# Involution stage of a vision tower: tap weights made by rows on chip, image rows loaded once, vertical shifts by products with shift matrices

**Profile.** One profiled execution on the slowest core, in us unless ns is written; L12 is line 12 of the kernel. 1 busy time (PEld: TensorE's weight loads), 2 busy tenths in 40 slices (PEclk: granted clock), 3 DMA queues, 4 the chain that ended last, 5 costly groups with the idle time before them and its releaser, 6 DMA issues. The chain is left out here.

```text
span 2877.8 us, 36460 instructions
## 1 busy us (share of the span) xinstructions
PE 2493.7 (87%) x14102; PEld 954.9 (33%) x14102; DVE 1842.1 (64%) x3015; ACT 1281.2 (45%) x1488; POOL 970.0 (34%) x748
## 2 busy tenths in 40 slices
PE   7027999999999978999795899999999998869998
PEld 0013333333333323333264443333233332233332
DVE  1966555555555536666665668999888884048887
ACT  3022333333333335555333566666666666733332
POOL 1934777767777760000034981000000000110000
PEclk9998999999999988999896899999999999969999
DMA  7000000000000010000000000000000000010000
GB/s 123 6 17 1 1 1 1 1 1 1 1 1 1 1 29 1 1 1 1 11 1 9 2 1 1 1 1 1 1 1 1 1 1 2 1 31 4 8 8 12
DMA packets 36879, 20.67 MB, mean 7 GB/s; under 512 B 31796, under 2 KB 35640, under 8 KB 36255
## 3 DMA queue, kind: packets, MB, share of 16 engines
q1 hardware_dynamic: 36708, 18.36, 3.3%
HBM read 15.65 MB, written 2.49 MB: 6 GB/s over the span
## 5 line engine op out<-in xcount | busy, mean ns | idle before, releaser
L1159 DVE TENSOR_REDUCE at_mx<-at_max_ps 128x1 f32<-128x512 f32 (+3 forms) x1152 | 669.9, 639 | 142.7 <-PE at_max_ps L1011 89.6
L1088 ACT ACTIVATE at_probs<-at_exp_ps 128x1024 f32<-128x1024 f32 (+3 forms) x576 | 523.8, 951 | 267.9 <-PE at_exp_ps L1033 208.1
L610 POOL TENSOR_TENSOR at_total<-at_total,at_probs 128x1024 f32<-128x1024 f32 x224 | 528.4, 2359 | 182.8 <-ACT at_probs L571 163.5
L657 DVE CUSTOM_DVE_ANT_0 at_with_bias<-at_max_ps,at_spread 128x1024 bf16<-128x1024 f32 x256 | 313.2, 1224 | 312.5 <-PE at_max_ps L488 312.1
L571 ACT ACTIVATE at_probs<-at_exp_ps 128x1024 f32<-128x1024 f32 x256 | 262.2, 1024 | 518.2 <-PE at_exp_ps L517 511.1
L1011 PE MATMUL at_max_ps<-at_KT,at_QT 96*128 96x512 bf16 (+3 forms) x1152 | 369.7, 370 | 5.6 <-DVE at_mx L1159 4.9
L1033 PE MATMUL at_exp_ps<-at_QT,at_KT 99*128 99x512 bf16 (+3 forms) x1152 | 332.4, 366 | 8.5 <-ACT at_probs L1088 5.0
L1423 PE MATMUL moe_up<-XT,moe_w 64*128 64x512 f32 x1280 | 333.5, 636 | 2.3 <-DVE moe_hidden L1559 1.9
L1566 DVE TENSOR_TENSOR moe_hidden<-moe_hidden,moe_gate_ps 128x1024 f32<-128x1024 f32 (+1 forms) x152 | 253.3, 1666 | 112.1 <-ACT moe_hidden L1504 101.6
L1048 PE MATMUL at_o_ps<-at_probs,at_V 128*32 128x512 f32 (+3 forms) x2304 | 290.4, 576 | 11.9 <-ACT at_probs L1088 11.8
L1131 POOL TENSOR_TENSOR at_heads<-at_heads,at_rec 128x1024 f32<-128x1024 f32 x16 | 30.4, 1901 | 744.9 <-DVE at_rec L1177 744.7
(11 more groups left out here) (272 smaller groups left out, 2912.3 us busy)
## 6 DMA issues: line engine op xcount, KB each, us to landing
x_rows<-x_rows_dram SPq DMA_DIRECT2D x8, 504.0 KB
x_chan<-x_chan_dram SPq DMA_DIRECT2D x2, 1024.0 KB, 9.8
x_rows<-x_rows_dram SPq DMA_DIRECT2D x4, 512.0 KB
out_dram<-U SPq DMA_DIRECT2D x16, 128.0 KB, 1.8
moe_w<-moe_w_dram SPq DMA_DIRECT2D x3, 576.0 KB
moe_w<-moe_w_dram SPq DMA_DIRECT2D x2, 704.0 KB
at_QT<-at_nm_turned SPq DMA_DIRECT2D x48, 4.0 KB
tap_weights_tok<-wd_scratch SPq DMA_DIRECT2D x4, 144.0 KB, 3.1
```

Of the source, the lines that this page charges most:

```text
L610: pool.tensor_tensor(block_sum, block_sum, probs[:, n % PROBS, :, :], ALU.add).then_inc(total_step, 1)
L657: dve.tensor_tensor_reduce(with_bias[:, :], max_ps[:, :, :].rearrange("p a q -> p (a q)"), spread[:, start:start + 1024], 1.0, LOWEST, ALU ...
L1088: act.activation(probs[:, units % PROBS, :, c0:QB], exp_ps[slot % 2][:, :, c0:QB], ACT.Exp, scale=HD ** -0.5).then_inc(slot_done, 1)
L1159: dve.tensor_reduce(mx[:, n % 2, h * SUB + s, c:c + 1], max_ps[maxes % MAX_BUFS][:, 0:keys], AX.X, ALU.max).then_inc(max_read, 1)
```

**Timings so far.**

| what | value |
|---|---|
| time, median of 3 runs | 2874.15 us (2873.45 to 2877.22) |
| time of the profiled execution | 2879.59 us |
| its span in the profile | 2877.8 us |
| busy: PE / VectorE / ScalarE / GpSimd | 2493.7 / 1842.1 / 1281.2 / 970.0 us |
| weight matmuls of the involution on PE (both lines) | 59.8 us busy, the first at 14.2 us |
| idle of VectorE before its first tap | 57.9 us |
| busy from 80 to 160 us: VectorE / GpSimd / PE | 79.5 / 79.0 / 0.0 us |
| busy from 220 to 240 us (next stage): VectorE / GpSimd | 18.2 / 13.6 us |
| DMA share from 40 to 60 us | 0.97 |

**Task.**

```python
b, c, h, w = x.shape                                     # 2, 64, 64, 64, float32
y = jnp.einsum('oc,bchw->bohw', conv1_w, x) + conv1_b[None, :, None, None]     # 64 -> 16
y = (y - bn_mean) * (bn_gamma * rsqrt(bn_var + BN_EPS)) + bn_beta
y = jax.nn.relu(y)
wdyn = jnp.einsum('ok,bkhw->bohw', conv2_w, y) + conv2_b[None, :, None, None]  # 16 -> 9
patches = _unfold(x)                                     # 3 x 3 shifts, zero padding
out = jnp.einsum('bckhw,bkhw->bchw', patches, wdyn)
return out.reshape(b, h * w, c)
```

**Change tried.** It replaces the whole stage. Both images go through one block-diagonal matmul for conv1 (8 of 512 columns on 128 partitions). conv2 is turned round: for each of the 64 image columns, the bottleneck of 128 image rows (33 x 128, held twice, once for each partition half) is the stationary operand and the 33 x 18 weights stream, so that the tap weights come out in PSUM with an image row to a partition. The bias is a 33rd row of ones. ScalarE copies them into SBUF. Two matmuls with shift matrices write the upper and lower taps' weights, shifted by one partition, into PSUM. The image is loaded once, in eight pieces of 8 channel pairs. For each piece VectorE forms the products of the six upper and lower taps and GpSimd those of the middle three; every operation of VectorE there has at most one input in SBUF, the others in PSUM. Part of the sums are left out of both engines: five matmuls with shift matrices add five partial sums in PSUM and move the upper and lower ones back by a partition. ScalarE copies the result into H. The part of the diff that is new code, with the removed lines (shown above) as "...":

```diff
@@ -57,137 +57,157 @@
 def involution_stage(nc, t, H):
...
+    ROWS = 8
+    CH = T // ROWS
+    CONV = B * N // B // QB
+    COLS = QB // S
+    PAIR = 2 * COLS
+    WIDE = B * 3
     with ExitStack() as ctx:
...
+        sb = lambda n, s, d=F32: ctx.enter_context(nc.sbuf_tensor("inv_" + n, s, d))
+        ps = lambda n: ctx.enter_context(nc.psum_tensor("inv_" + n, [P, QB], F32))
+        sem = stage_semaphores(nc, ctx, "inv_")
+        x = sb("rows", [P, CH, ROWS, S + 2])
+        xc = sb("chan", [B * C, S, S])
+        w1, w2 = sb("conv1", [B * C, B * CR]), sb("conv2", [B * CR + 1, 3 * WIDE])
+        shifts = sb("shifts", [P, 3, P])
+        bn = sb("bn", [B * CR, 8])
+        y = sb("bottleneck", [B * CR + 1, S, 2, S])
+        taps = sb("taps", [P, 3 * WIDE, S])
+        v_sum, v_last, v_all = sb("v_sum", [P, 2, QB]), sb("v_last", [P, 2, QB]), sb("v_all", [P, 2, QB])
+        g_sum, g_last, g_tmp = sb("g_sum", [P, 2, QB]), sb("g_last", [P, 2, QB]), sb("g_tmp", [P, QB])
+        v_tmp = sb("v_tmp", [P, 2, QB])
+        y_ps, wt_ps = [ps(f"y_ps{i}") for i in range(2)], [ps(f"wt_ps{i}") for i in range(2)]
+        tap_ps, acc_ps = [ps(f"tap_ps{i}") for i in range(2)], [ps(f"acc_ps{i}") for i in range(2)]
+        bn_in, w1_in, w2_in, shifts_in = sem("bn_in"), sem("w1_in"), sem("w2_in"), sem("shifts_in")
+        chan_in, rows_in = [sem(f"chan_in{i}") for i in range(CONV // 2)], [sem(f"rows_in{i}") for i in range(CH)]
+        ones_ready, bn_ready = sem("ones_ready"), sem("bn_ready")
+        y_mm, y_ready, wt_mm, taps_ready, taps_shifted = (
+            sem("y_mm"), sem("y_ready"), sem("wt_mm"), sem("taps_ready"), sem("taps_shifted"))
+        v_step, g_step = sem("v_step"), sem("g_step")
+        v_sum_ready, v_last_ready, v_all_ready = sem("v_sum_ready"), sem("v_last_ready"), sem("v_all_ready")
+        g_sum_ready, g_last_ready = sem("g_sum_ready"), sem("g_last_ready")
+        v_sum_mm, v_last_mm, v_all_mm, g_sum_mm, g_last_mm = (
+            sem("v_sum_mm"), sem("v_last_mm"), sem("v_all_mm"), sem("g_sum_mm"), sem("g_last_mm"))
+        copied = sem("copied")
+        grid = lambda a: a.rearrange("p (t w) -> p t w", t=ROWS)
+        image = lambda q: q // (CH // B)
         with nc.Block() as block:
             @block.sync
             def _(sp):
...
+                sp.dma_start(w1[:, :], t["conv1T"]).then_inc(w1_in, 16)
+                for i in range(CONV // 2):
+                    sp.dma_start(xc[:, i * PAIR:(i + 1) * PAIR, :],
+                                 t["x_chan"][:, i * PAIR:(i + 1) * PAIR, :]).then_inc(chan_in[i], 16)
+                    if i == 0:
+                        sp.dma_start(bn[:, 0:5], t["bn"]).then_inc(bn_in, 16)
+                        sp.dma_start(w2[:, :], t["conv2T"]).then_inc(w2_in, 16)
+                sp.dma_start(shifts[:, :, :], t["shifts"]).then_inc(shifts_in, 16)
+                for q in range(CH):
+                    sp.dma_start(x[:, q, :, :], t["x_rows"][:, q, :, :]).then_inc(rows_in[q], 16)
             @block.tensor
             def _(pe):
...
+                pe.wait_ge(w1_in, 16)
+                for n in range(CONV + 1):
+                    if n < CONV:
+                        if n % 2 == 0:
+                            pe.wait_ge(chan_in[n // 2], 16)
                         if n >= 2:
                             pe.wait_ge(y_ready, n - 1)
...
+                        pe.matmul(y_ps[n % 2][0:B * CR, :], w1[:, :],
+                                  xc[:, n * COLS:(n + 1) * COLS, :].rearrange("c w h -> c (w h)"),
                                   start=True, stop=True).then_inc(y_mm, 1)
                     if n:
                         m = n - 1
...
+                        if m == 0:
+                            pe.wait_ge(w2_in, 16)
+                            pe.wait_ge(ones_ready, 2)
                         pe.wait_ge(y_ready, m + 1)
...
+                        if m % 2 == 0 and m >= 4:
+                            pe.wait_ge(taps_ready, m // 2 - 1)
+                        for i in range(COLS):
+                            a = (m % 2) * COLS + i
+                            mm = pe.matmul(wt_ps[m // 2 % 2][:, a * 3 * WIDE:(a + 1) * 3 * WIDE],
+                                           y[:, m * COLS + i, :, :].rearrange("c a h -> c (a h)"), w2[:, :],
+                                           start=True, stop=True)
+                        if m % 2 == 1:
+                            mm.then_inc(wt_mm, 1)
+                pe.wait_ge(shifts_in, 16)
+                pe.wait_ge(taps_ready, CONV // 2)
+                for a in range(2):
+                    pe.matmul(tap_ps[a][:, 0:WIDE * S], shifts[:, 2 - 2 * a, :],
+                              taps[:, 2 * a * WIDE:(2 * a + 1) * WIDE, :].rearrange("p k w -> p (k w)"),
+                              start=True, stop=True).then_inc(taps_shifted, 1)
+                for q in range(CH):
+                    k = q % 2
+                    if q >= 2:
+                        pe.wait_ge(copied, q - 1)
+                    acc = acc_ps[k][:, :]
+                    pe.wait_ge(v_sum_ready, q + 1)
+                    pe.matmul(acc, shifts[:, 0, :], v_sum[:, k, :], start=True, stop=False).then_inc(v_sum_mm, 1)
+                    pe.wait_ge(v_last_ready, q + 1)
+                    pe.matmul(acc, shifts[:, 0, :], v_last[:, k, :], start=False, stop=False).then_inc(v_last_mm, 1)
+                    pe.wait_ge(g_sum_ready, q + 1)
+                    pe.matmul(acc, shifts[:, 1, :], g_sum[:, k, :], start=False, stop=False).then_inc(g_sum_mm, 1)
+                    pe.wait_ge(g_last_ready, q + 1)
+                    pe.matmul(acc, shifts[:, 1, :], g_last[:, k, :], start=False, stop=False).then_inc(g_last_mm, 1)
+                    pe.wait_ge(v_all_ready, q + 1)
+                    pe.matmul(acc, shifts[:, 2, :], v_all[:, k, :], start=False, stop=True).then_inc(v_all_mm, 1)
             @block.scalar
             def _(act):
                 act.wait_ge(bn_ready, 1)
                 act.activation(bn[:, 6:7], bn[:, 5:6], ACT.Sqrt).then_inc(bn_ready, 1)
                 act.wait_ge(bn_ready, 5)
...
+                for n in range(CONV + 2):
+                    if n < CONV:
                         act.wait_ge(y_mm, n + 1)
...
+                        src = y_ps[n % 2][0:B * CR, :].rearrange("c (w h) -> c w h", h=S).unsqueeze(2)
+                        act.activation(y[0:B * CR, n * COLS:(n + 1) * COLS, :, :],
+                                       src.broadcast_to([B * CR, COLS, 2, S]), ACT.Relu, bias=bn[:, 7:8],
                                        scale=bn[:, 6:7]).then_inc(y_ready, 1)
...
+                    if n >= 2 and n % 2 == 1:
+                        m = n // 2 - 1
+                        act.wait_ge(wt_mm, m + 1)
+                        src = wt_ps[m % 2][:, 0:PAIR * 3 * WIDE].rearrange("p (w k) -> p k w", k=3 * WIDE)
+                        act.activation(taps[:, :, m * PAIR:(m + 1) * PAIR], src, ACT.Copy).then_inc(taps_ready, 1)
+                for q in range(CH):
+                    act.wait_ge(v_all_mm, q + 1)
+                    act.activation(H[:, q * ROWS:(q + 1) * ROWS, :], grid(acc_ps[q % 2][:, :]),
+                                   ACT.Copy).then_inc(copied, 1)
             @block.gpsimd
             def _(pool):
...
+                pool.memset(y[B * CR:B * CR + 1, S // 2:S, :, :], 1.0).then_inc(ones_ready, 1)
+                pool.wait_ge(taps_ready, CONV // 2)
+                n = 0
+                for q in range(CH):
+                    k = q % 2
+                    tap = lambda j: taps[:, WIDE + 3 * image(q) + j:WIDE + 3 * image(q) + j + 1, :].broadcast_to([P, ROWS, S])
+                    src = lambda j: x[:, q, :, j:j + S]
+                    pool.wait_ge(rows_in[q], 16)
+                    if q >= 2:
+                        pool.wait_ge(g_sum_mm, q - 1)
+                    pool.tensor_tensor(grid(g_sum[:, k, :]), src(0), tap(0), ALU.mult).then_inc(g_step, 1)
+                    if q:
+                        pool.wait_ge(g_sum_ready, q)
+                    pool.tensor_tensor(grid(g_tmp[:, :]), src(1), tap(1), ALU.mult).then_inc(g_step, 1)
+                    if q >= 2:
+                        pool.wait_ge(g_last_mm, q - 1)
+                    pool.tensor_tensor(grid(g_last[:, k, :]), src(2), tap(2), ALU.mult).then_inc(g_last_ready, 1)
+                    n += 2
+                    pool.wait_ge(g_step, n)
+                    pool.tensor_tensor(g_sum[:, k, :], g_sum[:, k, :], g_tmp[:, :], ALU.add).then_inc(g_sum_ready, 1)
             @block.vector
             def _(dve):
...
+                dve.memset(y[B * CR:B * CR + 1, 0:S // 2, :, :], 1.0).then_inc(ones_ready, 1)
+                dve.wait_ge(bn_in, 16)
                 dve.tensor_scalar(bn[:, 5:6], bn[:, 4:5], 1e-5, None, ALU.add).then_inc(bn_ready, 1)
                 dve.wait_ge(bn_ready, 2)
                 dve.reciprocal(bn[:, 5:6], bn[:, 6:7]).then_inc(bn_ready, 1)
@@ -197,7 +217,39 @@
```

(102 more changed lines are left out.)

**Effect.** Faster: a run takes 2.3% less time than it did.

| what | before | after |
|---|---|---|
| median | 2875.68 us (2873.45 to 2880.05, 4 runs) | 2809.18 us (2806.79 to 2817.57, 4 runs) |
| ratio | | 0.9772, 95% interval 0.9747 to 0.9797 |
| time and span of the profiled execution | 2879.59 and 2877.8 us | 2807.28 and 2805.5 us |
| first tap on VectorE | 67.7 us | 52.0 us |
| last write of H | 163.6 us | 100.6 us |

The kernel is 66.5 us faster at the median. The stage itself ends 63.0 us earlier: its taps start 15.7 us earlier, and their loop is 47.3 us shorter.

What follows compares the result with a forecast made beforehand. VectorE was to set the tap loop's pace, with GpSimd and PE hidden: taps from 57 us, plus 49 and 2, end the stage at 108, 55 us earlier, shaded to 52. Predicted 2822 us, range 2808 to 2848.

Steps and rivals of the forecast that it cites:

- That VectorE with at most one input in SBUF isn't held up by GpSimd: New tap loop: VectorE has at most one SBUF input, so no hold-up; its 512-element operations take about 0.65 us.
- Length of the loop, 49 us for VectorE and 2 for the last matmul and copy: Tap loop: 72 VectorE operations at about 0.65 us with small gaps make 49 us; last matmul and copy add 2.
- That GpSimd and the matmuls hide behind VectorE, if the clock rises: Tap loop: GpSimd's 38 us and PE's 35 us stay hidden at 2.4 GHz; at 1.2 GHz PE needs 72, kernel 2844.
- Start of the taps at 57 us: Before the loop: weights start near 12 us, conv1 14, small conv2 matmuls 22 to 32, copy and two shift matmuls 4.
- The 3 us taken off the gain for more semaphores and unseen gaps: Whole kernel: the gain of 55 us was shaded to 52 for more semaphores and unseen gaps.
- A gain of 52 us: Whole kernel: stage end at 108 us, 55 less than before, shaded to 52; kernel 2822 us, chance of faster 0.97.
- That a barrier passes the saved time on: End of the involution: only this stretch changes, and a barrier passes every microsecond saved or lost to the kernel's end.
- The strongest way to slower: Involution: small matmuls take 55 us, taps from 85, exclusive loop 85; stage ends at 172, kernel 2883; chance of slower 0.02.

**Why the prediction was right, and where it was short.**

The forecast was 2822 us, a gain of 52; the kernel took 2809.2, a gain of 66.5, at the fast end of the stated range of 2808 to 2848.

The main cause: in the old tap loop VectorE and GpSimd kept each other waiting at nearly every operation, because both inputs of every VectorE operation lay in SBUF. The new loop gives VectorE at most one input in SBUF, and the two engines run side by side. With VectorE's tap weights and partial results kept in SBUF again and the work unchanged, the new loop grew from 48.6 to 77.5 us and the kernel from 2809.2 to 2843.4 us (3.5 us of that are a later start of the loop). This is the largest part of the 63.0 us by which the stage ends earlier:

| part | us | from |
|---|---|---|
| weights ready earlier | 15.7 | first tap at 67.7 and 52.0 us; 14.0 with the new weights before the old loop |
| VectorE's inputs in PSUM | 28.9 | loop 77.5 without it, 48.6 with it |
| sums on TensorE, in a loop with exclusion | 13.1 | loop 90.6 with the sums on the two engines, 77.5 without |
| not taken apart | 5.3 | the old loop's 95.9 less 90.6 |

The four terms make 63.0 us. They depend on the order in which they are taken: without exclusion the sums are worth 6.8 us. Taken at the other end, the old loop without GpSimd's share needs 54.3 us on VectorE in place of 94.5.

The first term isn't all the price of the trip through HBM. In the kernel before, ScalarE had finished the first image's weights at 46.5 us, but SyncE issued their write to HBM only at 56.9 us, behind the six loads of the second image that stand ahead of the write in the program:

```profile
34.36 22.46 SPq L107 DMA_DIRECT2D x_rows<-x_rows_dram  x6
45.81 0.68 ACT L154 ACTIVATE tap_weights<-wd_ps,conv_bias 9x512 f32<-9x512 f32 x1 [1.03 <-PE wd_ps L136]
56.87 3.55 SPq L113 DMA_DIRECT2D wd_scratch<-tap_weights  x1
```

So 10.4 of the 21.2 us between the finished weights and the first tap went by before the write was issued. No run moved the write ahead of those loads; how much of the 15.7 us that alone would have given is open.

- **That VectorE with at most one input in SBUF isn't held up by GpSimd: right.** Its operations took 0.68 to 0.70 us each beside a busy GpSimd. With only the weights moved to SBUF the multiplications took 0.80 to 1.42 us in the mean: 1.66 us beside GpSimd's operations, 0.70 while GpSimd waited. The Trainium skill, "SBUF — State Buffer", section "Who interferes with whom", states the same: a VectorE instruction with two SBUF inputs contends with a GpSimd instruction that reads SBUF, and one with at most one SBUF input, outside the two-port modes, does not. These runs agree on both halves: multiplications with weights in SBUF and GpSimd's operations came one of each every 1.58 us, while additions of the same run with one input in PSUM stayed at 0.68 us.
- **Length of the loop, 49 us for VectorE and 2 for the last matmul and copy: right.** It was 46.5 and 2.1. An operation lasts 0.69 us in the profile but the next starts after 0.60; the small gaps between dependent operations bring it to 0.65 us for each of the 72, so the 0.65 taken for an operation already held the gaps that were added to it.
- **That GpSimd and the matmuls hide behind VectorE, if the clock rises: right.** TensorE's granted clock was 0.50 from 20 to 60 us, with TensorE busy on the small weight matmuls and then on the first shift matmuls, and 0.98 to 1.00 from 60 to 100 us; a shift matmul cost 0.86 us start to start at 2.4 GHz against 1.71 at 1.2 GHz. Only matmuls of the loop's first piece ran at the lower level.
- **Start of the taps at 57 us: 5 us too late.** This was the mis-sized term. The first load landed at 8.7 us and not at 12; the rest was near: 14.2 us for conv1 (14), 26.5 for the small matmuls (22 to 32), 3.5 from the last of them to the first tap (4). About 3 us of the early start hang on a faster stretch of these matmuls, at 11 to 18 us, that three other profiles of the same weight code don't show: there the taps start at 55.2 to 55.5 us. With this and the shorter loop the stage ended at 100.6 and not at 108 us.
- **The 3 us taken off the gain for more semaphores and unseen gaps: wrong.** No such cost appeared. From the last write of H to the norm's first operation it takes 0.9 us in both kernels.
- **A gain of 52 us: the sign and the mechanism right, the size short by 14.** The measured gain is 66.5 us, of which 63.0 lie in the stage. The 14.5 us short are 7.4 for the stage's earlier end (100.6 and not 108), 0.6 for the old one's later end (163.6 and not 163), the 3 taken off, and 3.5 outside the stage, which are within the interval of the ratio (58 to 73 us). Behind the stage all eight profiled kernels have the same work, and it took from 2704.0 to 2713.3 us; before and after happen to be at the two ends, 9.3 us apart. In the profiled pair 5.2 us of this are in the first attention (norm to expert stage 930.3 and 925.1 us). No cause in the change was found for it.
- **That a barrier passes the saved time on: right.** The versions with a part of the change undone, too, moved the end of the kernel by what they moved the stage, within that spread of 9 us.
- **The strongest way to slower, small matmuls that don't overlap at all and exclusion still in force: neither came.** The small matmuls took 0.207 us a record, against the 0.43 of that way. With exclusion alone the new kernel would still have been faster, at 2843.4 us; its loop of 77.5 us is shorter than the 85 that this way gave it.

**What to carry to other kernels.**

Where VectorE and GpSimd work at the same time, compare the time of an operation with that of the same operation while the other engine is idle: 2.9 against 1.6 us for 1408 elements was most of the story here, and busy shares of 99% on both engines hid it. Before moving work off such a pair, see whether one input of VectorE can lie in PSUM; here that alone was worth 29 us of a 77 us loop, more than the 7 to 13 us of the sums moved to TensorE. A trip of small data through HBM to change its layout was replaced here by making the transposed operand the stationary one, in 64 matmuls (128 records of 0.2 us). Look first at when such a trip's transfers are issued: half of the old one's time went by behind loads that stood ahead of it.

**What the runs showed that I had not expected.**

The granted clock isn't to be trusted ahead of its first change. In the kernel before, from 20 to 40 us, it reads 1.00, yet TensorE, busy without a gap, finished 23 records, 0.87 us for 512 columns. In the new loop a record of 512 columns, on a full tile, took 0.86 us at 0.50 and 0.43 us at 1.00. One pair of like records settles it: 16 small weight records took 3.60 us where the changed kernel's clock reads 0.50 (20 to 40 us), and 3.60 us in the kernel with the sums moved back, whose clock reads 1.00 there. So the pace is read from the records.

```profile
20.00:40.00 20.00, 20.00 (x23) 1.25 (x22) 0.00 (x0) 8.01 (x12) 0.00 (x0) 1.00 0.84 153
```

The same weight matmuls ran at different paces in two profiles. In the changed kernel 16 small records took 2.24 us and a conv1 matmul 1.04 us before they fell back to 3.60 and 1.92; with the sums moved back they took 3.60 and 1.92 from the start. Of the changed kernel:

```profile
12.23 2.24 PE L135 MATMUL inv_wt_ps<-inv_conv,inv_bottleneck 33*128 33x18 f32 x16
14.40 1.04 PE L122 MATMUL inv_y_ps<-inv_chan,inv_conv 128*32 128x512 f32 x2
```

Of the kernel with the sums on VectorE and GpSimd:

```profile
12.42 3.60 PE L135 MATMUL inv_wt_ps<-inv_conv,inv_bottleneck 33*128 33x18 f32 x16
15.95 1.92 PE L122 MATMUL inv_y_ps<-inv_chan,inv_conv 128*32 128x512 f32 x2
```

It moves the first tap by about 3 us (52.0 and 52.7 in two of the profiles, 55.2 to 55.5 in three). Each kernel was profiled once, so whether it changes from one execution to the next, and has a part in the changed kernel's spread of 11 us, isn't shown.

Exclusion also lengthens GpSimd's operations, from 1.18 to 1.57 us, though GpSimd was ahead in the loop and had time to spare. What counts is whether the engine that sets the pace is held up, and here that was VectorE.
